# A transformer block on 8 cores: one weight slice's rounding spread over eight attention steps, and row extremes reduced tile by tile

**Trace summary.** The page is one execution under the profiler, slowest core; times in us unless marked ns, Lnnn a source line. Parts: engine busy times, 40 slices in busy tenths (PEclk is TensorE's granted clock), DMA queues, the critical chain, the costliest instruction groups (busy, mean ns, idle before and its releaser), DMA issues.

```text
span 2195.1 us, 35744 instructions; the slowest of 8 cores (2172.3 to 2195.1 us)
## 1 busy us (share of the span) xinstructions
PE 1874.2 (85%) x11794; PEld 1052.9 (48%) x11992; DVE 1279.8 (58%) x2224; ACT 1077.8 (49%) x1629; POOL 367.0 (17%) x544
## 2 busy tenths in 40 slices
PE   0330889999999999997889999999888889999996
PEld 0220455666657575755444444444444334444443
DVE  3880755555555656555567778777755145545461
ACT  4985326767667676764655666554588100000000
POOL 0100000101011111010012222211122413233230
PEclk9655899999999999999899999999999989999998
DMA  9999358777777767777247877775998877565651
GB/s 307 329 321 342 120 176 239 249 267 256 259 266 252 253 243 257 271 254 247 87 138 262 284 254 254 251 258 196 287 302 269 279 257 226 192 213 204 209 193 39
DMA packets 89588, 524.70 MB, mean 239 GB/s; under 512 B 12480, under 2 KB 12736, under 8 KB 38592
## 3 DMA queue, kind: packets, MB, share of 16 engines
q1 hardware_dynamic: 38016, 261.28, 35.6%
q0 software_dynamic: 46784, 244.35, 32.5%
q10 hardware_dynamic: 4608, 16.78, 2.9%
HBM read 472.02 MB, written 50.33 MB: 238 GB/s over the span
## 4 chain that ended last, share of the span: by engine, by line
PE 61%; DMA 15%; DVE 10%; issue 7%; ACT 5%; DVEq 0%; POOL 0%; SPq 0%; ACTq 0%; POOLq 0%
PE bk L1480 18%; PE ac L1301 9%; PE ac L1287 9%; PE bk L1375 8%; DMA ws<-wa 6%; PE ac L1294 4%; DMA ws<-w 3%; PE tp L1340 3%; PE op L1353 3%; PE bk L1456 3%; DMA ql<-o_d 2%; PE sp L1327 2%; PE ac L1375 2%; DMA ql<-h_d 2%; DVE wrn L613 1%
## 5 line engine op out<-in xcount | busy, mean ns | idle before, releaser
L1480 PE MATMUL bk<-w2q,hqT 128*128 128x512 bf16 x2007 | 448.1, 382 | 24.4 <-DVE w2q L616 16.1
L1375 PE MATMUL bk<-wr,xf 128*128 128x512 bf16 x1754 | 388.2, 380 | 7.5 <-DVE wr L616 5.4
L1480 PEld LDWEIGHTS bk<-w2q,hqT 128*128 128x128 bf16 x2048 | 201.0, 98 | 271.1 <-issue 36.2
L1022 ACT ACTIVATE ss<-ss 128x2048 f32<-128x2048 f32 x144 | 274.7, 1910 | 28.8 <-DMA ss<-w 14.6
L1375 PEld LDWEIGHTS bk<-wr,xf 128*128 128x128 bf16 x1792 | 175.2, 98 | 216.5 <-issue 9.1
L1135 ACT ACTIVATE pr<-sp,nb,qs 128x2048 bf16<-128x2048 f32 (+7 forms) x128 | 167.9, 1312 | 226.3 <-DVE nb L864 226.1
L613 DVE TENSOR_SCALAR w2n<-ws,wsc 128x1024 int16<-128x1024 f32 x128 | 126.5, 989 | 217.7 <-PE bk L1480 166.9
L1287 PE MATMUL ac<-xqT,wq 128*128 128x512 bf16 x991 | 231.3, 386 | 7.7 <-DVE wq L616 6.0
L1301 PE MATMUL ac<-wq,xqT 128*128 128x256 bf16 x2048 | 231.6, 273 | 5.7 <-ACT vv L1089 3.1
L861 DVE TENSOR_REDUCE mx<-sp 128x1 f32<-128x2048 f32 (+7 forms) x128 | 173.6, 1356 | 70.9 <-PE sp L1328 70.2
L1301 PEld LDWEIGHTS ac<-wq,xqT 128*128 128x128 bf16 x2048 | 198.4, 98 | 29.2 <-issue 6.4
(11 more groups left out here) (158 smaller groups left out, 2311.4 us busy)
## 6 DMA issues: line engine op xcount, KB each, us to landing
ws<-w SPq DMA_DIRECT2D x128, 1024.0 KB, 6.5
ss<-w POOLq DMA_DIRECT2D x110, 1024.0 KB, 7.7
ws<-wa SPq DMA_DIRECT2D x75, 1024.0 KB, 9.1
ss<-wa SPq DMA_DIRECT2D x18, 1024.0 KB, 13.7
sz<-w POOLq DMA_DIRECT2D x18, 1024.0 KB, 8.1
ss<-wp POOLq DMA_DIRECT2D x16, 1024.0 KB, 7.9
h_d<-hr POOLq DMA_DIRECT2D x128, 128.0 KB, 5.4
ws<-wp SPq DMA_DIRECT2D x16, 1024.0 KB, 7.0
```

Source lines behind the costliest of these rows:

```text
L1022: a.activation(buf[:, :], buf[:, :], AF.Abs, accum_out=cs[:, n:n + 1]).then_inc(a_sum.sem, a_sum.up(n))
L1375: m = te.matmul(acc[:, :], xf[t][:, cc * P:(cc + 1) * P], wr[f % 2][:, cc * 512:(cc + 1) * 512], start=(cc == 0), stop=(cc == CC - 1))
L1480: m = te.matmul(bk[t][:, :], hqT[q][t][:, (fc % 16) * P:(fc % 16 + 1) * P], w2q[n % 4][:, e * 512:(e + 1) * 512], start=(fc == 0), stop=(f ...
```

**Old kernel.**

| What | Value |
|---|---|
| profiled execution, device time | 2196.61 us |
| its span on the slowest core | 2195.1 us |
| TensorE matmul busy | 1874.2 us (85%) |
| VectorE busy | 1279.8 us (58%) |
| last attention period, 1014 to 1129 us | TensorE busy 88.55 of 115.00 us |
| rest of the w1 product, 1129 to 1537 us | TensorE busy 397.38 of 408.00 us |
| between it and the rescaling of h, 1537 to 1554 us | TensorE busy 13.37, VectorE 14.23 of 17.00 us |
| projection and rescaling of h, 1554 to 1764 us | TensorE busy 172.66 of 210.00 us, DMA share 0.91 |

**Task.**

```python
xn = _layernorm(x)
# attention branch
qkv = _bitlinear(xn, w_qkv)               # 2048 -> 3 * 2048
attn = softmax(where(causal, q @ k.T * SCALE, NEG))
a = _bitlinear(attn @ v, w_proj)          # 2048 -> 2048
# feed-forward branch
h = gelu(_bitlinear(_layer_norm(xn), w1) + b1)    # 2048 -> 8192
f = _bitlinear(_layer_norm(h), w2) + b2           # 8192 -> 2048
# inside it: xq = clip(round(xn * 127 / max|xn|)) by row, so the rows' extremes of h are needed
out = x + a + f
```

**Patch.** In the last period, the pieces NA+4 to NA+7 are made ternary by one half per slot over slots 0 to 7, where before each of the slots 0 to 3 did both halves of one piece. The row maxima and minima of h are taken for one row tile at a time, as soon as the tile's running extremes are final, in the units 123 to 127 and after them; before, two instructions took all 8 tiles at the end.

```diff
                 elif sg < NSLOT:
-                    if s < 4:
-                        tern_half(NA + 4 + s, 0)
-                        tern_half(NA + 4 + s, 1)
+                    if s < 8:
+                        tern_half(NA + 4 + s // 2, s % 2)
                     for u in early(s):
                         z_evac(u)
...
+            def row_ext(u):
+                t = u % NT
+                v.wait_ge(v_run.sem, v_run.at(u))
+                v.tensor_reduce(hst[:, t:t + 1], rmx[:, t * 512:(t + 1) * 512], op=ALU.max,
+                                axis=AX).then_inc(v_small.sem, v_small.up())
+                v.tensor_reduce(hst[:, 8 + t:9 + t], rmn[:, t * 512:(t + 1) * 512], op=ALU.min,
+                                axis=AX).then_inc(v_small.sem, v_small.up())
...
                 z_evac(u)
                 run_ext(u - 2)
+                if u >= 123:
+                    row_ext(u - 3)
             run_ext(126)
+            row_ext(125)
             run_ext(127)
-            v.wait_ge(v_run.sem, v_run.n)
-            v.tensor_reduce(hst[:, 0:8], bass.AP(rmx, 0, [[NT * 512, P], [512, NT], [1, 512]]), op=ALU.max,
-                            axis=AX).then_inc(v_small.sem, v_small.up())
-            v.tensor_reduce(hst[:, 8:16], bass.AP(rmn, 0, [[NT * 512, P], [512, NT], [1, 512]]), op=ALU.min,
-                            axis=AX).then_inc(v_small.sem, v_small.up())
+            row_ext(126)
+            row_ext(127)
```

**Outcome.** New time over old: 0.9964, so close to no change.

The changed kernel takes 2191.8 us, the median of 14 runs, against 2196.91 us for the kernel before, also in 14 runs. The ratio is 0.9964 with a 95% interval of 0.9948 to 0.9979, that is 7.9 us less (0.0036 x 2196.91; 4.6 to 11.4 us). The profiled execution took 2191.61 us with a span of 2190.1 us on core 4, the slowest; TensorE was busy 1895.9 us (87%), VectorE 1276.8 us (58%).

The account below looks back on a forecast made before the run. The prediction took the last attention period to be bound by a chain through VectorE and the rest of the w1 product by TensorE. It summed 9 + 2 = 11 us off 2203.6, that is 2192 us, range 2180 to 2203.

Parts of the forecast that it names:

- The wait would go, about 9 us: Last attention period: VectorE's 9.56 us wait for the fourth piece's load goes, gaining about 9 us.
- The load would be hidden, and the halves moved into slots 4 to 7 cost nearly nothing: Last attention period: load lands near 1047, needed at about 1052; moved halves cost 1.2 us each, mostly within VectorE's waits.
- The forecast's way to a slower kernel: Last attention period: later requests bring the stall back in slots 6 to 8, some 12 us; late reductions cost 1; 2207 us.
- The rest of the w1 product should keep the gain: Behind the last attention period: the rest of the w1 product is bound by TensorE and should keep the about 9 us.
- The row extremes would save 2 us: End of the w1 product: tile-wise reductions save 2 us, with at most 3.5 us to be had before ScalarE's table load.
- The count of what VectorE saves: End of the w1 product: some four units hide 3.4 us, pieces cost some 0.8 us more, leaving about 2.6 us.
- the step that ScalarE would be free at nearly the same moment as before: End of the w1 product: ScalarE issues loads of h until 1546.5, then loads the table, which now starts at 1550.03.
- The forecast's further step: Stage behind the square root: close to the limit of the DMA queues, it may swallow even the 2 us.
- 11 us of 2203.6 in all: Whole kernel: 9 us from the attention period plus 2 us from the row extremes, that is 2192 us.

**Why the prediction was right, and which terms were off.**

The main cause of the measured gain is one wait. Before the change VectorE reached the fourth piece of the second w1 slice in slot 3 of the last attention period, before its load had landed; on the 8 cores it stood 4.0 to 9.6 us for it, 7.1 us on the mean. With the pieces spread over eight slots no core waits at all, and the period takes 108.44 us against 118.55. With the spread alone the kernel took 2193.9 us beside 2204.27 for the kernel before, with only the fourth piece put off to slot 6 2194.66 us, and with only the row extremes taken by tile 2202.62 us.

**The wait would go, about 9 us.** Right in kind and nearly in size, but the sum was made up otherwise. The forecast took 9.56 us from the slowest core, and nothing else. The stage fell by 10.1 us on the mean of the cores while their mean wait was 7.1 us. Most of the other 3 us is TensorE's clock, which between 26 and 46 us into the period was granted at 0.75 on the mean of the cores before and at 1.00 after. The matmuls of the w1 unit in the slot behind the wait took 5.31 us on the mean before, at a granted clock of 0.68, and 3.62 us after, at 1.00; from the row maximum of that slot to the next one it was 8.3 us before, on every core 7.9 or more, and 5.8 us in the changed kernel and in the one that only puts the fourth piece off. That is 2.5 us which the forecast did not have. No run changed the clock alone. That the term came out near the measured 10.1 us is in part luck: it took the slowest core's wait for the mean, and left the clock out. In the Trainium skill, "TensorE: Matmul & The Clock Gate", section "What's actually happening", TensorE's clock falls to 1.2 GHz when the engine idles and is full again once it has been busy. By that rule, the trace agrees: 10.77 us idle, then a stretch at 0.53, then 1.00.

**The load would be hidden, and the halves moved into slots 4 to 7 cost nearly nothing.** Right, and with more room than forecast. The load was requested 10.56 us into the period on the slowest core (1025.67 - 1015.11) against 7.65 before (1020.95 - 1013.30), 2.9 us later where about 3 were forecast. But it did not land later by as much: it landed 26.6 us into the period on the mean of the cores, against 27.7 before. In both kernels it stands behind eight copies of the normalized rows that SyncE issued just ahead of it, and lands 2.5 to 3.5 us after the last of them. On the slowest core it landed at 1042.22 and was needed only at 1052.67. VectorE still waits for TensorE ahead of the evacuation of a w1 unit in slot 4 (1.09 us), and the halves of the slots 5 to 7, some 3.6 us of work, lengthen the way from the row maximum of slot 5 to that of slot 8 by 0.55 us only (17.75 to 18.30). The forecast's way to a slower kernel, in which the wait comes back in slots 6 to 8, did not occur on any core. That the work per slot is not the cause is shown by the kernel that leaves slots 0 to 2 as full as before and makes the fourth piece in slot 6: 108.99 us for the period.

**The rest of the w1 product should keep the gain.** Not settled. In one profile each it took 399.90 us before and 402.68 after, 405.36 with the spread alone and 405.87 with only the fourth piece put off. Two things are seen there. TensorE waits for VectorE's ternary weights, 4.3 us on the mean before and 5.4 after; VectorE itself stands for loads of the attention output there, 37.0 us before and 37.5 after. And on six of the eight cores of the changed kernel the first 8 us of the stage have a granted clock of 0.81 to 0.87, on none before. But with the row extremes alone, which leave the attention period as it was, it was 402.99 us, four of its cores show that lower clock too, and single cores of the kernel before lie between 395.0 and 404.0. The spans of the cores over several runs bound what was given back: with the spread alone the mean span of a core fell by 9.1 us (2189.8 to 2180.7, means over 20 and 5 runs), with only the fourth piece put off by 7.1 us (to 2182.8, 6 runs), while the attention period was 10.8 and 9.6 us shorter in the profiles. By this estimate about 2 us were lost behind the period, not 5; where and why is open.

**The row extremes would save 2 us.** This is the term that was mis-sized: the stretch in which this part acts, from the first projection unit to the first rescaling of h, fell from 17.04 to 16.34 us on the mean of the cores, and on four of the eight, the slowest among them, it was even longer (17.2 to 17.5). With this part alone the stretch was 16.25 us and the kernel took 2202.62 us beside 2204.27, a ratio of 0.9998; its interval, from 0.0014 less to 0.001 more, is too wide to tell 0 from 2 us by itself.

The count of what VectorE saves held: its reductions end 9.07 us behind the first projection unit (1536.61 + 0.68 - 1528.22) against 12.03 before (1544.06 + 4.41 - 1536.44), 3.0 us earlier where 2.6 were forecast. What failed is the step that ScalarE would be free at nearly the same moment as before. The extra reductions in the last five units push the last tile of h back, so that its store is issued 3.83 us behind the first projection unit (1532.05 - 1528.22) against 2.68. That is 1.15 us; the store then also took longer to land, 4.6 us on the mean of the cores against 2.8, for a reason that is not shown. So on the slowest core ScalarE begins to issue the loads that wait for that store 9.41 us behind the mark, against 5.25 before, and the table load stands behind all six of them. VectorE waits 1.8 to 4.7 us for the square root by core, where it waited 1.36 before.

With four of the six loads put behind the square root the stretch fell to 14.51 us and VectorE's wait to 1.36 us on every core, so that was the limit. The time did not show it: that kernel's ratio was 0.9968, the change's 0.9964. The forecast's further step, that the next stage may swallow the gain, is neither shown nor excluded by this. In the Trainium skill, "VectorE: DVE Perf Modes", section "The perf-mode tier table (the rule you actually need)", `tensor_reduce` has only its slowest mode. The trace agrees in that 512 bf16 elements take 0.68 us in it, and 0.41 to 0.42 us in the running maximum.

**11 us of 2203.6 in all.** The measured 7.9 us lack most of the 2 us of the row extremes and what was given back behind the attention period; the period itself gave 1 us more than forecast. That the forecast time of 2192 us meets the measured 2191.8 is luck: the kernel before came out at 2196.91 us in 14 runs, 6.7 us under the 2203.6 that the sum started from, and the gain was smaller than forecast.

**What to carry to other kernels.**

When an in-order engine waits for one late load, look at when the load's buffer came free, at what stands ahead of it in its queue, and at when the data is really used; moving that one piece of work a few steps later can be worth the whole wait, and more where TensorE idles behind it and comes back at a lower clock. Before shortening a serial step, list what else its successor waits for, and whether the new placement delays it: here the loads that ScalarE issues in order stood right behind the reductions. Look at a wait on all cores: the slowest core's 9.56 us stood beside 4.0 us on another in the same execution.

**What the runs showed of the hardware.**

The same wait cost the cores of one execution 4.0 to 9.6 us, although all run one program. Between 26 and 46 us into the attention period, the stretch around and behind its end, the granted clock was 0.66 on the cores that waited 9.3 us or more, and 0.83 on those that waited 5.5 us or less. The price of the lower clock did not grow in step: in the slot behind the wait it was 2.7 to 2.8 us on the former and 2.1 to 2.4 us on the latter (8.5 to 8.6 and 7.9 to 8.2 us from row maximum to row maximum, against 5.8 after). On the slowest core, part of the longer stretch fell into TensorE's own idle time: from 1036.9 to 1047.6 us the granted clock was 0.64.

A load that was requested 2.8 us later on the mean of the cores did not land later (26.6 against 27.7 us into the period, one profile each). Eight copies stood ahead of it in its queue, and it landed 2.5 to 3.5 us after the last of them in either kernel: when a load lands can hang on what stands ahead of it more than on its own request.

From the issue of the last store of h to ScalarE's first load behind it, the profiled cores took 2.57 us before (1539.12 to 1541.69) and 5.58 us after (1532.05 to 1537.63), and the store landed 2.40 to 3.75 us after its issue before and 3.72 to 5.46 us after, by core: the end of a short store cannot be taken as fixed when a 3 us gain hangs on it.
